# GpSimd: the scaled keys and values formed ahead of the block substitution

### Which function is being tuned?

```python
v = v * beta[..., None]
kb = k * beta[..., None]
att = jnp.where(tri, 0.0, -(kb @ jnp.swapaxes(k, -1, -2)))
for i in range(1, chunk):
    upd = jnp.einsum('bhnj,bhnjk->bhnk', att[..., i, :], att)
    att = att.at[..., i, :i].add(upd[..., :i])
att = att + jnp.eye(chunk, dtype=att.dtype)
u = att @ v
w = att @ kb
...
u_adj = u_i - w_i @ S
o_i = q_i @ S + local @ u_adj
S = S + jnp.swapaxes(k_i, -1, -2) @ u_adj
```

### Which lines change?

In GpSimd's `main`, the call that forms `vk` moves from behind the call that solves the blocks to ahead of it. Both keep their waits and operations.

```diff
             def main(b, d, e, nxt):
                 if b is not None:
+                    vk_of(b)
                     solve(b)
-                    vk_of(b)
```

### What does the profiler show before the change?

The page is one execution under the profiler, slowest core; times in us unless marked ns, Lnnn a source line. Parts: engine busy times, 40 slices in busy tenths (PEclk is TensorE's granted clock), DMA queues, the critical chain, the costliest instruction groups (busy, mean ns, idle before and its releaser), DMA issues. The chain is left out here.

```text
span 1945.2 us, 22843 instructions
## 1 busy us (share of the span) xinstructions
PE 1674.0 (86%) x8588; PEld 1121.7 (58%) x8588; DVE 982.2 (50%) x2206; ACT 545.7 (28%) x1180; POOL 760.6 (39%) x948
## 2 busy tenths in 40 slices
PE   4358899898989888977449999999995999999997
PEld 2245666566565656565327666677763566666664
DVE  3438798979898897875541110111102433344322
ACT  3242525353442526121211111111111322222221
POOL 1656667575757584831132333343212110111100
PEclk9579899999999897969669999999997999999999
DMA  3010111111111110100422233333211000000000
GB/s 107 17 23 17 23 49 23 28 44 28 44 28 44 28 33 2 50 22 22 141 86 46 55 83 80 84 87 75 30 17 41 1 22 22 22 23 22 12 1 22
DMA packets 108318, 77.99 MB, mean 40 GB/s; under 512 B 57384, under 2 KB 101424, under 8 KB 108208
## 3 DMA queue, kind: packets, MB, share of 16 engines
q1 hardware_dynamic: 95920, 59.74, 10.8%
q0 software_dynamic: 12288, 16.79, 5.0%
HBM read 51.34 MB, written 25.17 MB: 39 GB/s over the span
## 5 line engine op out<-in xcount | busy, mean ns | idle before, releaser
L383 DVE SCALAR_TENSOR_TENSOR a_firT<-a_v_ch,a_fir_lw,a_firT 128x511 f32<-128x511 f32 (+14 forms) x480 | 342.5, 778 | 0.0
L1530 DVE TENSOR_SCALAR ex_y<-ps,gT 128x256 f32<-128x256 f32 x64 | 31.0, 484 | 409.6 <-PE ps L1485 409.6
L1485 PE MATMUL ps<-ex_w,ex_hT 128*128 128x256 f32 x1024 | 223.5, 379 | 0.0
L1474 PE MATMUL ps<-ex_xT,ex_w 128*128 128x512 f32 x512 | 222.6, 595 | 0.0
L1440 POOL DMA_INDIRECT acc_dram<-ex_y,idxT x64 | 100.0, 1562 | 294.4 <-DVE ex_y L1530 294.4
L1485 PEld LDWEIGHTS ps<-ex_w,ex_hT 128*128 128x128 f32 x1024 | 194.0, 190 | 29.5 <-issue 3.8
L1512 ACT ACTIVATE ex_hT<-ps 128x512 f32<-128x512 f32 x128 | 76.4, 597 | 368.8 <-PE ps L1474 368.8
L1474 PEld LDWEIGHTS ps<-ex_xT,ex_w 128*128 128x128 f32 x512 | 97.9, 191 | 120.0 <-issue 119.6
L693 POOL TENSOR_TENSOR a_prod<-a_Yp,a_spare 128x126 f32<-128x126 f32 (+22 forms) x248 | 152.7, 616 | 26.3 <-DMA a_Yp<-y_dram 6.7
L1087 PE MATMUL ps<-a_firT,a_w_f 128*128 128x512 f32 x256 | 130.2, 633 | 18.7 <-DVE a_firT L383 18.7
L695 POOL TENSOR_TENSOR a_spare<-a_spare,a_prod 128x126 f32<-128x126 f32 (+22 forms) x248 | 133.1, 537 | 19.4
(11 more groups left out here) (275 smaller groups left out, 2955.5 us busy)
## 6 DMA issues: line engine op xcount, KB each, us to landing
ex_w<-in_L_ffn_w SPq DMA_DIRECT2D x16, 1024.0 KB, 8.5
a_xa<-in_L_attn_hidden_states SPq DMA_DIRECT2D x8, 512.0 KB, 4.1
a_xr<-in_L_attn_hidden_states SPq DMA_DIRECT2D x8, 512.0 KB, 4.6
a_Yp<-y_dram SPq DMA_DIRECT2D x16, 256.0 KB, 3.8
acc_dram<-a_xr SPq DMA_DIRECT2D x8, 512.0 KB, 4.4
xn_dram<-a_gxn SPq DMA_DIRECT2D x8, 512.0 KB, 3.2
l_xw<-acc_dram SPq DMA_DIRECT2D x8, 512.0 KB, 3.9
out<-l_xw SPq DMA_DIRECT2D x8, 512.0 KB, 2.9
```

The source lines that it names most:

```text
L383: nc.vector.scalar_tensor_tensor(out[:, kind, c, s:], v, w[:, c, n - 1 - s:n - s], out[:, kind, c, s:], ALU.mult, ALU.add).then_inc(fir_st ...
L1474: ins = nc.tensor.matmul(ps[:, n % 4, :], w1[j][:, c, f * P:(f + 1) * P], xT[j][:, c, half * 512:(half + 1) * 512], start=c == 0, stop=c = ...
L1485: ins = nc.tensor.matmul(dn_slot(n), hT[half][:, f, (n % 4) * CAP:(n % 4 + 1) * CAP], w2[j][:, f, :], start=f == 0, stop=f == FB - 1)
```

### How fast was the old version?

| what | value |
|---|---|
| median of 3 runs | 1946.99 us (1945.18 to 1948.05) |
| profiled execution, its own time | 1945.18 us |
| profiled execution, span | 1945.2 us |
| mean granted TensorE clock | 0.918 |
| PE busy | 1674.0 us (86%) |
| DVE busy | 982.2 us (50%) |
| ACT busy | 545.7 us (28%) |
| POOL busy | 760.6 us (39%) |
| POOL L693 and L695, the substitution | 152.7 and 133.1 us |
| PE L975 (`z32`), idle before it for `TT` by DMA | 55.6 us in 8 waits |

### What did the forecast say?

The prediction took the loop through GpSimd's solve and TensorE's z32, without slack, to bound the kernel. 21 us of delay and 10 us of clock made 31 us, minus a little for overlap: 1976 us from 1947, range 1960 to 1988.

### Faster or slower?

The kernel now needs 2.4% more time.

The changed kernel took 1992.5 us in the median of four runs (1989.24 to 1993.08), the kernel before 1946.72 us in the same comparison. The ratio is 1.0235, with a 95% interval from 1.0218 to 1.0252: 45.8 us slower. The prediction was 1976 us, with a range of 1960 to 1988.

The account below looks back on a forecast made before the run.

Parts of the forecast that it names:

- No slack takes the delay up: Loop ending in TensorE's wait for TT: what delays solve delays z32, the projections, VectorE's work and the next solve.
- the opposite case named in the prediction: Join: VectorE, busy nine tenths of it, sets its length, not z32; time stays at 1947 us; chance of same 0.05.
- Behind `solve`, `vk` held up nobody: GpSimd, old order: it idled 1.6 us after vk's eight operations, and vk is read late in the join.
- `solve`, pushed back, saves 2.6 us: GpSimd's solve: seven or eight operations fall behind the filter's end at 613.3 and save some 0.35 us each.
- `vk`, beside the filter, grows by perhaps 1 us: GpSimd's eight vk operations, 4.6 us before, now beside VectorE's filter steps: perhaps 1 us longer.
- the estimate of 3.1 us for a middle sequence: Net delay of solve on GpSimd, about 3.1 us; 15.5 us for five middle sequences.
- less than 4.6 us: Delay of solve stays under vk's 4.6 us, because solve's operations are slower beside VectorE's filter steps.
- The three edge sequences: First, second and last sequence wait 3.3, 0.7 and 2.8 us for Yp before solving, hiding a part; 5.5 us together.
- TensorE's clock: z32 and projections: 3 us more waiting drops three or four full-clock iterations to the lower level; 3.5 times 2.8 us, 10 us.
- A little for overlap: A little taken off the 31 us sum of the solve delay and TensorE's clock.
- The two terms: Later solve on GpSimd, 21 us over all sequences, and TensorE's lower clock in z32 and the projections, 10 us.

### Why was the prediction wrong?

The direction and the mechanism were right, the size was not: 31 us were summed up, 29 us given, and 45.8 us measured. The main cause of the measured outcome is that `solve`, GpSimd's substitution, ends about 5.2 us later for each of the five middle sequences (from 43.0 to 48.2 us after the power that ends the join), 31.3 us in all eight. That delay goes round a loop without slack: TensorE's first matmuls on the solved blocks, `z32`, wait for them, and the rest of the join (up to GpSimd's next power) stands behind `z32`. A further 14.3 us are lost in the joins, because TensorE then waits 4 to 7 us for the solved blocks and runs `z32` and the projections behind it mostly at the lower clock (granted 0.58 in place of 1.00 in the join looked at).

- "No slack takes the delay up": right. In the kernel before, with six added matmuls that made TensorE come to `z32` late by 19.6 us in sum and nothing changed on GpSimd, the last `z32` started 14.9 us later, since the joins gave back 5.2 us, TensorE being at the upper clock in more of them; the kernel took 1962.1 us where the kernel before took 1945.2 us on the same chip. In three joins that had been at the upper clock already, `z32` came 2.7 to 4.4 us later and the join behind it still took 48.5 us. That also disposes of the opposite case named in the prediction, in which VectorE would absorb the delay.

- "Behind `solve`, `vk` held up nobody": right. The stretch from the end of `solve` to `z32` is unchanged (62.1 and 62.2 us over eight sequences), and nothing was gained by taking `vk` away from there.

- "`solve`, pushed back, saves 2.6 us because its last operations fall behind the end of VectorE's filter steps, beside which they are slower": right. It went from 42.0 to 39.6 us, 2.5 us less by the timelines.

- "`vk`, beside the filter, grows by perhaps 1 us": this is the step that failed. The eight operations of `vk`, the scaled keys and values, grew by 3.1 us, from 4.6 to 7.7 us; one took 1.03 us in place of 0.61 us. With 3.1 in place of 1 the estimate of 3.1 us for a middle sequence (4.6 - 2.6 + 1 is rather 3.0) becomes 5.2 us, the measured value, and 15.5 us become 26.1 us: 10.6 of the 16.8 us between 29 and 45.8. I had read the slowing of small operations, 0.35 us each, and then gave `vk` only 0.13 us each without a row for it; 0.35 us each would have made 2.8 us. By one measure for both, eight operations come into the filter's shadow and seven or eight leave it, so that the prediction's "less than 4.6 us" fails too: the delay is about what `vk` takes alone, or a little more. In the changed kernel with VectorE's filter held until `vk` was done, the two did not meet and the delay of a middle sequence was still 4.6 to 5.0 us; that kernel took 1985.0 us. So what I subtracted for the slower operations of `solve` was owed back by `vk`.

- The three edge sequences: 5.5 us forecast, 5.2 us measured (-2.2, +4.6 and +2.8 us). The sum agrees by luck. The first sequence gained, since a product of 9.57 us at the start of its `solve` fell to 0.47 us.

- TensorE's clock, "3.5 times 2.8 us": 10 us forecast, 14.3 us measured in the joins, a second term that was too small. The four joins that had been wholly or mostly at the upper clock, from 48.5 to 50.2 us, went to 51.2 to 52.4 us, 12.4 us together; the other three added 1.9 us. The mechanism is shown: with six matmuls put into the wait and nothing else changed, the stretch of `z32` and the projections was back at full speed in four of the six later joins (a granted clock of 1.00 in the one looked at), 16.9 us returned in these six, and the ratio to the kernel before fell from 1.0235 to 1.0165, the time from 1992.5 to 1979.4 us. The Trainium skill, page "TensorE: Matmul & The Clock Gate", section "What's actually happening", says that "the default state is throttled, and activity releases the throttle", between 1.2 and 2.4 GHz. The trace agrees: 0.58 after 6.6 us without a matmul, 1.00 after the filled wait.

- "A little for overlap", 2 us taken off: there was none. The two terms simply add, since one acts before `z32` and the other behind it.

With `vk` in an idle stretch of GpSimd's join, ahead of `solve` but not in front of it, the kernel took 1957.9 us, 0.6% over the kernel before, and `solve` ended 43.0 us after the power, as before. The order of the two calls is therefore not what costs, but `solve` starting later. That kernel also lost 8.8 us in its six later joins. `vk` slowed VectorE's filter steps there by 5.6 us in all, which explains a part; TensorE's projections at the lower clock, after waits as short as in the kernel before, go with the rest, and why the clock fell there stays open.

### What carries over to other kernels?

On an engine that runs a loop's critical chain, work that nobody waits for belongs behind the chain; put in front, it costs its full duration each time round, and more where TensorE, having waited for the chain, runs what follows at the lower clock. When work changes places beside an engine that slows it, count the slowing for what moves in and for what moves out with the same measure; here 3.1 us moved in and 2.5 us out. If the wait in front of a matmul stretch grows, price the stretch behind it at both clocks from rows that show each.

### What did the runs show of the hardware?

GpSimd and VectorE slowed each other where both took two operands from SBUF. An operation of `vk`, 0.57 us from start to start alone, took 1.00 us beside the filter, and the filter 0.94 us a step in place of 0.66 us when held away from it. The Trainium skill, page "SBUF — State Buffer", section "Who interferes with whom", says that a VectorE instruction with two SBUF inputs contends with a GpSimd instruction that reads SBUF. The Trainium skill, the same page, section "SBUF: two separate sides", adds that whichever of the two starts first has the shared pair of ports for its whole instruction, while the other is fully blocked. The filter step is such an instruction, and the slowing agrees with the first; but a pair takes 1.0 us here, less than the 1.23 us of the two in turn, so for part of their time they do run together, where the page has one of them wait in full.

VectorE's steps with one tensor operand were slowed too. In the first sequence of the changed kernel four of them ran beside `vk` and took 2.49 us; in the kernel before, beside nothing but GpSimd's memsets and its wait, they took 1.49 us (first the changed kernel, then the kernel before):

```profile
65.33 2.49 DVE L356 TENSOR_SCALAR a_xn<-a_xa,a_mean,a_rstd 128x256 f32<-128x256 f32 x4 [1.18 <-POOL a_rstd L667]
...
65.32 1.49 DVE L356 TENSOR_SCALAR a_xn<-a_xa,a_mean,a_rstd 128x256 f32<-128x256 f32 x4 [1.18 <-POOL a_rstd L667]
```

A GpSimd operation can also be held far longer than one VectorE step. In the kernel before, the first product of the first `solve` took 9.57 us:

```profile
69.48 9.57 POOL L693 TENSOR_TENSOR a_prod<-a_Yp,a_spare 128x31 f32<-128x31 f32 x1 [3.25 <-DMA a_Yp<-y_dram]
...
72.28 6.66 DVE L383 SCALAR_TENSOR_TENSOR a_firT<-a_v_ch,a_fir_lw,a_firT 128x510 f32<-128x510 f32 x10
```

It ended at 79.05 us, when VectorE's unbroken run of filter steps ended at 78.94 us. In the kernel with `vk` in the idle stretch, the first `vk` operation took 2.87 us in one join and ended 0.5 us after the run of filter steps beside it. In the changed kernel, where `vk` was under way before the run began, the same first product took 0.47 us. That being under way first is the reason was not tried.

TensorE's clock fell behind waits that I had taken for harmless. With the filter held until `vk` was done, after 1.88 us at `z32` the projections took 6.65 us, at a granted clock of 0.62 for `z32` and the projections together; with `vk` in the idle stretch, after 0.65 us, they took 5.40 us, at 0.77; in the kernel before, after 0.70 us, they took 3.70 us, at 1.00. The last wait alone therefore doesn't tell the clock of the stretch behind it.
